# Layer 0 routing and experts in one block, with weighing that follows the products at a shrinking distance

### Which function is being tuned?

```python
logits = x @ gate_w.T
scores = jax.nn.sigmoid(logits)
scores_for_choice = scores + gate_bias[None, :]          # 64 experts in 8 groups
group_scores = sum of the best 2 of each group; keep the best 4 groups
masked = jnp.where(emask > 0, scores_for_choice, 0.0)
_, topk_idx = jax.lax.top_k(masked, TOP_K)               # 8 experts
topk_w = take(scores, topk_idx) / (sum + 1e-20) * 2.5
rw = zeros((T, E)).at[arange(T)[:, None], topk_idx].add(topk_w)

def _mlp(x, gw, uw, dw):
    return jax.nn.silu(x @ gw.T) * (x @ uw.T) @ dw.T
routed = einsum('eth,te->th', vmap(_mlp over experts)(x), rw)   # every expert, every token
out = routed + _mlp(x, Sg, Su, Sd)                              # shared expert
```

### What was edited?

The two blocks become one (`moe_l0`). The logits, the sigmoid, the split of X into high and low parts and the loads and splits of the first weight chunks move into the normalise block ahead of it (`AheadMoeL0`). In the new block all engines' queues follow one table, `weighed(n)`: which groups are weighed while the gate and up products of group n are made. Groups 0 to 27 get their products with no weighing; from group 28 on weighing follows 20 groups behind, and every eight groups one more is weighed, until the distance is 2. The hidden values wait in 24 buffers `T`. VectorE's routing steps are interleaved with such products. The shared chunks have one down product in full fp32 and no high and low parts. Weight chunks have eight split buffers and four raw ones; the low part of a weight chunk from the ninth on is made by VectorE instead of GpSimd. GpSimd still makes the hidden low part of one group in four. The routing chain finds the two best of a group by halving maxima and minima instead of reductions, and ScalarE instead of VectorE copies the turned weights. Layer 0's and layer 1's attention share their output buffers, and the filler matmuls (`keep_busy`) at the start of layer 1 are distributed otherwise.

```diff
+                    if ahead is not None and g >= 2:
+                        ahead.logits_of(pe, g - 2, done, base + g - 1, C[g - 2])
                 spread_inverse(NG - 1)
+                if ahead is not None:
+                    for g in range(NG - 2, NG):
+                        ahead.logits_of(pe, g, done, base + g + 1, C[g])
...
+                        ahead.high_of_x(act, g - 2, done, base + g - 1)
+                if ahead is not None:
+                    for g in range(NG - 2, NG):
+                        ahead.high_of_x(act, g, done, base + g + 1)
+                    for g in range(NG):
+                        ahead.scores_of(act, g, C[g])
+
+            if ahead is not None:
+                @block.gpsimd
+                def _(pool):
+                    for c in range(ahead.FIRST):
+                        ahead.split(pool, c)
+                    for g in range(NG):
+                        ahead.low_of_x(pool, g)
...
+    def load_chunk(self, sp, c):
+
+        if c >= NRAW:
+            self.await_low(sp, c - NRAW)
+        if NRAW <= c < NRAW + CHS:
+            sp.wait_ge(self.down_done, (c - NRAW + 1) * NG)
+        sp.dma_start(self.RAW[c % NRAW][:], self.a["w_chunks"][c]).then_inc(self.w_loaded[c % NRAW], 16)
+
+    def split(self, pool, c):
+
+        raw, high, low = self.RAW[c % NRAW], self.WH[c % NSLOT], self.WL[c % NSLOT]
+        pool.wait_ge(self.w_loaded[c % NRAW], (c // NRAW + 1) * 16)
+        if c >= NSLOT:
+            pool.wait_ge(self.down_done, (c - NSLOT + 1) * NG)
+        self.nc.gpsimd.tensor_copy(high[:], raw[:]).then_inc(self.w_high, 1)
+        if c < NSLOT:
+            pool.wait_ge(self.w_high, c + 1)
+            self.nc.gpsimd.tensor_tensor(low[:], raw[:], high[:].bitcast(F32), ALU.subtract).then_inc(self.w_low_pool, 1)
+
+    def split_low(self, dve, c):
+
+        raw, high, low = self.RAW[c % NRAW], self.WH[c % NSLOT], self.WL[c % NSLOT]
+        dve.wait_ge(self.w_high, c + 1)
+        self.nc.vector.tensor_tensor(low[:], raw[:], high[:].bitcast(F32), ALU.subtract).then_inc(self.w_low_dve, 1)
+
+    def await_low(self, eng, c):
+
+        if c < NSLOT:
+            eng.wait_ge(self.w_low_pool, c + 1)
+        else:
+            eng.wait_ge(self.w_low_dve, c - NSLOT + 1)
...
+    NR = 3
+    NH = 4
+    TURN = 20
+    BEHIND = 20
+    LAG = 3
+    NTR = 24
+    NSH = CHS * NG
+    NCH = CHS + CH0
+    N = NCH * NG
+    CATCH_UP = 8
+    FIRST_WEIGHED = NSH + BEHIND
+
+    def weighed_by(n):
+
+        if n < FIRST_WEIGHED:
+            return NSH
+        return min(N, n - BEHIND + 1 + min(BEHIND - 2, (n - FIRST_WEIGHED) // CATCH_UP))
+
+    def weighed(n):
+
+        return range(weighed_by(n - 1), weighed_by(n))
...
+    def on_pool(n):
+
+        return n % NG == 3
...
+                for c in range(NRAW, NSLOT + NRAW):
+                    ahead.load_chunk(sp, c)
...
+                for n in range(FIRST_WEIGHED, N + LAG):
+                    if n % NG == 2 and NSLOT + NRAW <= n // NG + 1 + NRAW < NCH:
+                        ahead.load_chunk(sp, n // NG + 1 + NRAW)
+                    for m in weighed(n):
+                        if m % NG == NG - 1 and m // NG + NR < NCH:
+                            load_route(m // NG + NR)
...
+                for c in range(ahead.FIRST, NSLOT + 1):
+                    ahead.split(pool, c)
+                for n in range(FIRST_WEIGHED, N + LAG):
+                    if n % NG == 2 and n // NG + 2 < NCH:
+                        ahead.split(pool, n // NG + 2)
+                    for m in weighed(n - 1):
+                        if on_pool(m):
+                            low(m)
...
+                def turn_weights():
+
+                    pe.wait_ge(weights_ready, 1)
+                    pe.wait_ge(silu_done, TURN)
+                    pe.wait_ge(mul_done, TURN)
+                    for g in range(NG):
+                        for t in range(TG0):
+                            last = nc.tensor.transpose(banks[g][0:NE0, t * P:(t + 1) * P], rw[:, g * TG0 + t], consts["ident"][:])
+                        last.then_inc(turned, 1)
+
+                def down_shared(n):
+
+                    pe.wait_ge(mul_done, n + 1)
+                    nc.tensor.matmul(acc[n % NG][:], RAW[n // NG][:, 2, :], T[n % NTR][:], start=(n < NG), stop=True,
+                                     skip_group_check=True).then_inc(down_done, 1)
...
                 for n in range(N):
-                    s, g = n // NG % NW, n % NG
+                    s, g = n // NG % NSLOT, n % NG
+                    if n == TURN:
+                        turn_weights()
+                    if n < NG:
+                        pe.wait_ge(ahead.x_split, g + 1)
                     if g == 0:
-                        pe.wait_ge(w_split[s], n // NG // NW * 2 + 2)
+                        ahead.await_low(pe, n // NG)
                     if n >= 2:
                         pe.wait_ge(silu_done, n - 1)
+                    if TURN <= n < TURN + 2:
+                        pe.wait_ge(kept, 2 * (n - TURN + 1))
                     product(psG[n % 2], s, 0, g).then_inc(gate_ready, 1)
                     if n >= 2:
                         pe.wait_ge(mul_done, n - 1)
                     product(psU[n % 2], s, 1, g).then_inc(up_ready, 1)
-                    if n >= LAG:
-                        down(n - LAG)
-                for n in range(N - LAG, N):
+                    if 3 <= n < NSH + 3:
+                        down_shared(n - 3)
+                    for m in weighed(n - LAG):
+                        down(m)
+                for n in range(weighed_by(N - 1 - LAG), N):
...
+                for n in range(N + LAG):
+                    if n == TURN:
+                        for g in range(NG):
+                            act.wait_ge(turned, g + 1)
+                            nc.scalar.activation(RT[:, grp(g)], banks[g][0:NE0, :], ACT.Copy).then_inc(kept, 1)
+                    if n < N:
+                        silu(n)
+                    for m in weighed(n - 1):
+                        high(m)
...
+                def product(n):
+
                     dve.wait_ge(up_ready, n + 1)
                     dve.wait_ge(silu_done, n + 1)
-                    if n < NSH:
-                        h_free(n)
-                        nc.vector.tensor_tensor(HT[n % NH][:], SG[n % 2][:], psU[n % 2][:], ALU.mult).then_inc(h_ready, 1)
-                        dve.wait_ge(h_ready, n + 1)
-                        dve.sem_inc(mul_done, 1)
-                        if n:
-                            low(n - 1)
-                        continue
-                    nc.vector.tensor_tensor(T[n % 2][:], SG[n % 2][:], psU[n % 2][:], ALU.mult).then_inc(mul_done, 1)
-                    low(n - 1)
+                    if NTR <= n < NTR + NSH:
+                        dve.wait_ge(down_done, n - NTR + 1)
+                    elif n >= NTR and on_pool(n - NTR):
+                        dve.wait_ge(low_pool, low_on_pool(n - NTR))
+                    nc.vector.tensor_tensor(T[n % NTR][:], SG[n % 2][:], psU[n % 2][:], ALU.mult).then_inc(mul_done, 1)
+
+                def weigh(n):
+
+                    c, g = n // NG, n % NG
                     dve.wait_ge(mul_done, n + 1)
-                    h_free(n)
                     if g == 0:
-                        dve.wait_ge(route_loaded[c % NW], route_count(c))
-                    nc.vector.tensor_tensor(HT[n % NH][:], T[n % 2][:], ROUTE[c % NW][:, grp(g)], ALU.mult).then_inc(h_ready, 1)
-                low(N - 1)
+                        dve.wait_ge(route_loaded[c % NR], route_count(c))
+                    nc.vector.tensor_tensor(T[n % NTR][:], T[n % NTR][:], ROUTE[c % NR][:, grp(g)], ALU.mult).then_inc(h_ready, 1)
...
+                def link(ins, then=0):
+
+                    links[0] += 1
+                    ins.then_inc(step, 1)
+                    for _ in range(then):
+                        product(products[0])
+                        products[0] += 1
+                    dve.wait_ge(step, links[0])
...
+                link(v.tensor_tensor(ch, sc[:], ahead.bias[:].unsqueeze(1).to_broadcast([P, NT_TOK, NE0]), ALU.add))
+
+                v.tensor_tensor(upper, by_group[:, :, 0:4], by_group[:, :, 4:8], ALU.max)
+                link(v.tensor_tensor(lower, by_group[:, :, 0:4], by_group[:, :, 4:8], ALU.min), 1)
...
+                    link(v.max(top[:, t], t1[:, t]))
+                    link(v.match_replace(t2[:, t], top[:, t], t1[:, t], 1e30), t % 2)
...
+                v.tensor_tensor(rw[:], t1, den[:].unsqueeze(2).to_broadcast([P, NT_TOK, NE0]), ALU.mult).then_inc(weights_ready, 1)
+                for n in range(products[0], BEHIND + NSH):
+                    product(n)
+                for n in range(FIRST_WEIGHED, N + LAG):
+                    if n < N:
+                        product(n)
+                    if n % NG == 2 and NSLOT <= n // NG + 1 < NCH:
+                        ahead.split_low(dve, n // NG + 1)
```

(122 more changed lines are left out.)

172 lines of the change are left out of this document (87 added, 85 removed).

### What does the profiler show before the change?

The page is one execution under the profiler, slowest core; times in us unless marked ns, Lnnn a source line. Parts: engine busy times, 40 slices in busy tenths (PEclk is TensorE's granted clock), DMA queues, the critical chain, the costliest instruction groups (busy, mean ns, idle before and its releaser), DMA issues. The chain is left out here.

```text
span 1400.3 us, 21389 instructions
## 1 busy us (share of the span) xinstructions
PE 1279.3 (91%) x7374; PEld 711.9 (51%) x7374; DVE 1114.2 (80%) x1726; ACT 898.5 (64%) x1503; POOL 481.3 (34%) x988
## 2 busy tenths in 40 slices
PE   5898987169999999999889999999999998999998
PEld 2222224157777777777643232223222337777776
DVE  5677763758999999999758788888889747688886
ACT  4988873034555555555453788888888866767775
POOL 4565551014334343334142244224422422221210
PEclk8898988579999999999999999999999999999999
DMA  5422200064666666666236555434342201121200
GB/s 156 127 56 66 63 21 7 0 134 110 147 143 154 148 151 151 147 146 152 79 113 146 111 156 133 121 102 104 88 123 61 53 11 52 62 91 46 91 31 31
DMA packets 70020, 135.87 MB, mean 97 GB/s; under 512 B 13031, under 2 KB 44328, under 8 KB 63112
## 3 DMA queue, kind: packets, MB, share of 16 engines
q1 hardware_dynamic: 68760, 133.46, 37.5%
q10 hardware_dynamic: 1152, 1.05, 0.2%
HBM read 116.87 MB, written 16.29 MB: 95 GB/s over the span
## 5 line engine op out<-in xcount | busy, mean ns | idle before, releaser
L1589 ACT ACTIVATE a_PR<-n1a_C 128x512 f32<-128x512 f32 x576 | 299.6, 603 | 79.5 <-PE n1a_C L1495 79.4
L1604 DVE CUSTOM_DVE_ANT_0 OC_last<-a_mring,a_COR 128x1024 bf16<-128x1024 f32 x256 | 302.6, 1218 | 42.4 <-PE a_mring L1462 42.1
L1432 POOL TENSOR_SCALAR_AFFINE_SELECT a_PR<-a_PR 128x128 f32<-128x128 f32 x512 | 136.2, 296 | 250.2 <-ACT a_PR L1589 249.7
L868 ACT ACTIVATE e_HH<-e_H 128x512 fp32r<-128x512 f32 x184 | 116.4, 633 | 158.3 <-DVE e_H L916 157.5
L1495 PE MATMUL n1a_C<-a_QP,a_KP 74*128 74x512 bf16 (+3 forms) x768 | 176.1, 332 | 4.4 <-ACT a_PR L1589 3.5
L402 ACT ACTIVATE a_PR<-a_ring,a_ng 128x1024 f32<-128x1024 f32 (+1 forms) x160 | 150.2, 1045 | 26.0 <-PE a_ring L345 26.0
L427 DVE TENSOR_SCALAR a_PR<-a_PR,a_lo,a_hi 128x1024 f32<-128x1024 f32 (+1 forms) x160 | 119.2, 763 | 56.1 <-ACT a_PR L402 55.6
L1514 PE MATMUL n1a_C<-a_PR,a_V 128*9 128x512 f32 (+3 forms) x1536 | 152.1, 492 | 0.0
L887 DVE TENSOR_TENSOR e_HL<-e_H,e_HH 128x512 fp32r<-128x512 f32 x138 | 139.4, 1010 | 13.5 <-DVE e_H L904 0.5
L810 POOL TENSOR_TENSOR e_HL<-e_H,e_HH 128x512 fp32r<-128x512 f32 x46 | 78.5, 1706 | 180.5 <-ACT e_HH L868 180.5
L1883 DVE TENSOR_TENSOR e_HL<-e_GL,e_HH 128x512 fp32r<-128x512 f32 x144 | 109.5, 765 | 38.3 <-ACT e_HH L1851 34.7
(11 more groups left out here) (257 smaller groups left out, 2252.6 us busy)
## 6 DMA issues: line engine op xcount, KB each, us to landing
e_ROUTE<-routing SPq DMA_DIRECT2D x24, 704.0 KB
a_QP<-q_parts SPq DMA_DIRECT2D x72, 192.0 KB
e_RAW<-in_w_chunks SPq DMA_DIRECT2D x46, 192.0 KB, 7.4
a_QM<-q_parts SPq DMA_DIRECT2D x64, 128.0 KB, 2.8
e_GATE<-gates SPq DMA_DIRECT2D x8, 1024.0 KB, 4.4
e_ROUTE<-routing SPq DMA_DIRECT2D x8, 640.0 KB
a_KP<-k_parts SPq DMA_DIRECT2D x24, 192.0 KB
e_ROUTE<-routing SPq DMA_DIRECT2D x8, 576.0 KB
```

Of the source, the lines that this page charges most:

```text
L868: nc.scalar.activation(HH[n % NH][:], HT[n % NH][:], ACT.Copy).then_inc(high_done, 1)
L1432: last = nc.gpsimd.affine_select(out=d, in_=d, compare_op=keep, fill=0.0, base=0, pattern=[[step, P]], channel_multiplier=-step)
L1589: nc.scalar.activation(PR[:, g % NPR, j, :], ring[n % NRING][:], ACT.Exp).then_inc(s_read, 1)
L1604: nc.vector.tensor_tensor_reduce(out=junk[:, i % 2, :], in0=mring[k % 2][:], in1=COR[:, c:c + S], scale=1.0, scalar=-3.0e38, op0=ALU.mult, ...
```

### How fast was the old version?

| what | before |
| --- | --- |
| time, median of 3 (lowest to highest) | 1408.93 us (1408.24 to 1410.01) |
| the profiled execution, its own time | 1402.02 us |
| its span | 1400.3 us |
| PE, DVE, ACT, POOL busy over the span | 1279.3, 1114.2, 898.5, 481.3 us |
| granted TensorE clock, mean | 0.946 |

### What did the forecast say?

Bounds: VectorE's routing chain from 245 to 295 us, then TensorE always busy in the experts with VectorE nearly so. The stage ends at 651 instead of 689, 38 us less; 3 us given back makes 1374 us, range 1359 to 1393.

### Faster or slower?

The edit saved 2.4% of the run time.

| what | before | after |
| --- | --- | --- |
| time, median of 4 (lowest to highest) | 1408.59 us (1406.18 to 1410.01) | 1374.47 us (1371.47 to 1377.29) |
| ratio, 95% interval | | 0.9759 (0.973 to 0.9788) |
| the profiled execution, its own time | 1402.02 us | 1376.67 us |
| its span | 1400.3 us | 1374.9 us |
| granted clock, mean | 0.946 | 0.958 |

The account below looks back on a forecast made before the run.

Parts of the forecast that it names:

- Filling idle TensorE with the products of 28 groups: During routing: idle TensorE gets the gate and up products of 28 groups and the shared down products; no separate size given.
- Routing starts near 245 us: Before the routing chain: logits, sigmoid and the split of X move ahead, so routing starts near 245 us.
- The chain with its 20 products ends at 286 us: VectorE's routing chain: estimated 27 us, plus 20 products of 0.65 us; last result near 286 us.
- Turn, store and first load of routing weights take 16 us: Between chain and experts: turn, store and first load take an estimated 16 us, so weighing starts near 302 us.
- Both engines end 345 us after the first weighing: Experts: TensorE and VectorE both end near 345 us after 302; with 4 us of tail the stage ends at 651.
- the forecast had given back 3: Whole kernel: 3 us of the 38 us gain given back for clock and start.
- TensorE's own work behind the first weighing takes 340 us: Experts, after weighing starts: TensorE owes 1,464 matmuls, at 2.09/9 us each 340 us.
- GpSimd's own weight subtraction goes away: Experts: GpSimd stops subtracting for weights, so VectorE, owing 311 us plus waits for GpSimd, is given 330 to 350 us.
- VectorE and TensorE end about equally late: Experts: both engines end near 345 us after weighing starts at 302 us.
- The doubled slots of catching up: Experts, in the slower case: doubled slots and collisions with GpSimd push VectorE to 10 us per chunk of four groups.
- The filler in layer 1 counts as nothing: Start of layer 1: the changed filler was counted as nothing.
- The slower rival, 10 us per chunk of four groups on VectorE: Experts: VectorE takes 390 us over 39 chunks, stage ends at 696 us, kernel at 1416 us; chance of slower 0.03.

### Why was the prediction right, and what was right only in sum?

(A group is one weight chunk with 512 tokens, nine matmuls on TensorE. The weighing is VectorE's multiplication by the routing weights. A low part is what is left of a value after its rounded high part is subtracted. The turn is the transposition of the routing weights on TensorE.)

The total held: 1374 us was forecast and 1374.47 measured, 34.1 us less than before. The main cause is the part of the change that has nothing to do with overlap: work moved ahead of the routing and a shorter routing chain let the first expert product come earlier, and behind it TensorE waits less. With nothing at all made during the routing chain, and the weights' low parts on GpSimd as before the change, the kernel took 1379.94 us against 1406.93 before: 27 us (ratio to before 0.9812; 0.9759 for the whole change). The overlap and the move of the weights' low parts to VectorE, together, add only 5.5 us more by the medians, 7.5 by the ratios. In the kernel without them the stage, from the first copy of the normalise block ahead of the routing to the first addition of the experts' sums to X, took 431.1 us against 459.2 before and 428.6 in the changed kernel. Of these 28.0 us 19.6 lie before the first product (logits, sigmoid, split of X and first weights in the normalise block; a chain of 27.6 instead of 31.1 us; no second block) and 8.4 behind it: 4.3 up to the 21st group, where the kernel before had once lost 2.8 us to a late low part of GpSimd's, and 8.3 by the pace from there on (2.04 instead of 2.09 us a group), less 4.2 of a longer tail.

Filling idle TensorE with the products of 28 groups, with which the prediction introduced the gain, is worth less: 11.1 us when GpSimd makes the weights' low parts (1379.94 to 1368.83). The traces show two prices: the products stretch the chain from 27.6 to 41.1 us (42.3 in the changed kernel), and in the middle VectorE sets the pace, so that 138 products instead of 147 pass in 300 us. With VectorE making the low parts the overlap is worth 22.8 us (1397.25 to 1374.47). Taken out of the changed kernel alone it would pass for two thirds of the gain. But that assignment costs 17.3 us without overlap and 5.6 with it, and this difference of 11.7 us is half of the 22.8.

Point by point:

- Routing starts near 245 us: it started at 250.4, and 5.1 of that is the later end of the attention in that execution. Right.
- The chain with its 20 products ends at 286 us: 292.8, less the 5.1 us is 287.6. Right within 2 us.
- Turn, store and first load of routing weights take 16 us: they took 19.0 (292.75 to 311.71). Undersized by 3 us. TensorE had products for nearly all of that time; VectorE waited 1.65 us for the load.
- Both engines end 345 us after the first weighing (VectorE's first multiplication by the routing weights), plus 4 of tail: measured 352.2 us (311.71 to 663.90) against 349. Right in size, and 3 us short. The experts ended at 663.9 us instead of 651, of which 5.1 us are the attention; the other 7.8 are these small terms (1.6 of the chain, 3.0 of the turn and load, 3.2 of this one), for which the forecast had given back 3.
- TensorE's own work behind the first weighing takes 340 us, at 2.09 us for nine matmuls: too much. The 2.09 held waits of its weight loads for GpSimd's low parts, 12.0 us in 300, though TensorE's busy time read 320 of 320 us. With VectorE's subtraction for the weights' low parts cut to 128 x 8 elements, 1,369 matmuls passed in 310 us, 2.04 us for nine; the 1,464 would take some 332 us, by my estimate. It didn't show in the total, since VectorE ended later.
- **The step that failed is "GpSimd's own weight subtraction goes away", counted as relief for VectorE.** The time given to VectorE, 330 to 350 us, held; the reason did not. The subtraction only changed its engine. With GpSimd making it again and no overlap, the kernel got 17.3 us faster (1397.25 to 1379.94). With the overlap it took 1368.83 instead of 1374.47 us, stage 421.5 instead of 428.6; here the two intervals overlap, so the gain of 5.6 us is likely but not shown by the times alone. With the subtraction cut to 128 x 8 elements on VectorE, which leaves the work out, the kernel took 1358.86 us, 15.6 less. For four products VectorE spent 9.12 us of recorded durations with the subtraction on GpSimd and 9.52 with it on its own queue.
- VectorE and TensorE end about equally late: VectorE is the slower one. With the subtraction cut, TensorE was busy for 310 of 310 us; in the changed kernel for 293.1 of 300. The doubled slots of catching up (two groups weighed beside one product) are not the cost: without any catching up the kernel took 1377.85 us, 3.4 more.
- The filler in layer 1 counts as nothing: 711.0 us from the first addition to the end in both kernels.
- The slower rival, 10 us per chunk of four groups on VectorE, did not come: the 352.2 us over 39 chunks are 9.0 us a chunk.

Part of the exact hit is chance. The stages in the traces differ by 30.6 us and the medians by 34.1, the rows of before came from an execution of 1402.02 us while the gain was taken off 1408.93, and the same attention code ended anywhere from 217.2 to 223.7 us in the profiled executions.

What stays open: the 19.6 and the 8.4 us are read from two traces and were not undone piece by piece. The kernels without overlap also load and split the weight chunks from the fifth on at other places in the queues; what that alone is worth was not tried, and another such order, with a stall of 8.1 us in it, took 1408.75 us. And that the wait for GpSimd's hidden low parts vanished because a weight chunk has eight slots instead of three, and not because of its new place in the queue, was argued and not tried.

### What carries over to other kernels?

Filling an idle engine is worth the idle time less what the filling adds to the chain that it hides behind, and less what the groups weighed later cost on the engine that then sets the pace: here a TensorE idle for 30 us gave 11. First take off the chain what can be done ahead of it, and shorten the rest; by the traces the first product came 19.6 us earlier for that, with no overlap at all. Moving an operation away from a neighbour that blocks you is relief only if it leaves your own queue too. Compare the wait that it caused (up to 0.8 us here: 1.53 instead of 0.69) with what it costs on the engine that paces the stage, and ask who waits for its result. And undo a part of a change under both assignments of the work beside it: the same overlap was worth 11.1 us under one and 22.8 under the other.

### What did the runs show of the hardware that was not expected?

VectorE's cost from colliding with GpSimd moves from one instruction to another with the order of the queue, and only a part of it goes away. The hidden low parts had a mean of 1,055 ns and the weighing 684 before, 758 and 832 after, 851 and 806 with all weight splits on GpSimd, 693 and 964 without overlap, 742 and 801 with both of these, 839 and 682 without catching up. One weighing and three quarters of a hidden low part, which is a group's share, make 1.48, 1.40, 1.44, 1.48, 1.36 and 1.31 us; at the undisturbed 0.69 us each it would be 1.21. The product of silu and up, which has one input in PSUM, had 679 to 682 ns in all of them. The mean of one group of instructions says little; the time per weight chunk does.

The lower clock after an idle stretch cost little. In the kernel with nothing made during the chain and the weight splits on GpSimd, TensorE had no matmul for 30.1 us before the turn. The granted clock was 0.50 (1.2 GHz) from 255 to 284 us and 1.00 (2.4 GHz) from 284 to 290; the gate and up matmuls of the first group took 2.6 us from 281.54 to 284.16, those of the second 1.4:

```profile
281.00:284.00 3.00, 3.00 (x11) 2.41 (x10) 0.00 (x0) 2.64 (x4) 0.00 (x0) 0.50 0.72 160
284.00:290.00 6.00, 6.00 (x26) 4.61 (x25) 2.75 (x4) 2.22 (x4) 0.00 (x0) 1.00 0.70 147
```

So the idle stretch cost about 1.2 us of slow matmuls in the products (my estimate), little beside the 11.1 us that filling it saved. The filled kernel didn't escape the lower clock either: TensorE waited 4.1 us for the last step of the routing chain, and from 292.8 to 297.5 us the granted clock was 0.50.

```profile
292.80 1.06 PE L856 MATMUL e_psG<-ident,r_rw 128*64 128x128 f32 x4 [4.13 <-DVE r_rw L1006]
```
